# Four-layer graph network on eight cores: layer 3 with stacked split scores, values mixed for four heads at once, and a new static order

### What is the reference?

```python
h = relu(layernorm(x)); x = x + L0(h)   # one-head graph attention, 256 nodes, 256 features
h = relu(layernorm(x)); x = x + L1(h)   # four-head attention, output attention, FFN, layernorm
h = relu(layernorm(x)); x = x + L2(h)   # deg * (h Wi + b) + adj @ (h Wj)
h = relu(layernorm(x)); x = x + L3(h)   # the layer that is changed:

def _L3_gnn_ref(h, adj, Wq, bq, Wk, bk, Wv, bv, Wo, bo):     # 8 heads of 32
    q = split_heads(h @ Wq.T + bq)
    k = split_heads(h @ Wk.T + bk)
    v = split_heads(h @ Wv.T + bv)
    scale = 1.0 / np.sqrt(D_HEAD)
    scores = jnp.einsum('bhqd,bhkd->bhqk', q, k) * scale
    scores = jnp.where(mask, -jnp.inf, scores)
    attn = jax.nn.softmax(scores, axis=-1)
    out = jnp.einsum('bhqk,bhkd->bhqd', attn, v)
    out = out.transpose(0, 2, 1, 3).reshape(b, n, D_MODEL)
    return out @ Wo.T + bo
```

### What does the change do?

The three score products of a head are no longer three matmuls over 32 rows each. SyncE copies the high and low parts of queries and keys, pair of heads by pair, into two stacked tiles of 96 rows (three transfers of 128 KB inside SBUF for each pair, four pairs for each slot), and one matmul over 96 rows makes a head's scores. Stacked tiles have two buffers. The rounds run in another sequence (pairs 0 and 1 alternate, then 2 and 3), so that two rounds in a row cover four heads of one query tile. `smix` is called once for two rounds and puts four heads next to each other, each in its own 32 columns; the turned probabilities get a second buffer at the address of HH, and the values V move to the address of X. The step durations, arrival times and priorities of the scheduler are replaced, so the order on every engine is new.

```diff
+PAIRS = H3 // PAIR
...
-         "vs": ("A", 478), "score": ("P", 646), "smax": ("D", 686), "sprob": ("A", 986), "spturn": ("P", 434),
...
+         "vs": ("A", 478), "stack": ("S", 1400, 4200), "score": ("P", 240, 420), "smax": ("D", 686), "sprob": ("A", 986), "spturn": ("P", 434),
...
-FAVOUR = (0, 558512, -116344, -1212)
...
+FAVOUR = (2969623, 1058038, -116144, -117947)
...
+def round_of(h):
+
+    return h // 4 * 2 + h % 2, h % 4 // 2
+
+
+def last_round(p):
+
+    return p // 2 * 4 + 2 + p % 2
...
@@ -211,17 +221,20 @@
     add(("klo", 0), ("ks", 0))
     add(("v", 0), ("k", 0), ("qlo", 0))
     add(("vs", 0), ("v", 0))
+    for p in range(PAIRS):
+        add(("stack", p), ("klo", 0), ("score", last_round(p - 2)) if p > 1 else None)
     for h in range(H3):
-        add(("score", h), ("smax", h - 1) if h else ("klo", 0), ("spvals", h - 2) if h > 1 else None)
+        add(("score", h), ("stack", round_of(h)[0]), ("smax", h - 1) if h else None, ("spvals", h - 2) if h > 1 else None)
         add(("smax", h), ("score", h), ("smax", h - 1) if h else None, ("sprob", h - 2) if h > 1 else None)
         add(("sprob", h), ("smax", h), ("spturn", h - 1) if h else None)
-        add(("spturn", h), ("sprob", h), ("smax", h + 1) if h + 1 < H3 else None, ("smix", h - 1) if h else ("v", 0))
+        add(("spturn", h), ("sprob", h), ("smax", h + 1) if h + 1 < H3 else None, ("smix", h // 2 - 1) if h > 1 else ("v", 0))
         add(("spvals", h), ("spturn", h))
-        add(("smix", h), ("spvals", h), ("vs", 0))
+        if h % 2:
+            add(("smix", h // 2), ("spvals", h), ("vs", 0))
     add(("rinv", GATS), ("sprob", H3 - 1))
     add(("oturn", 0), ("rinv", GATS), ("spvals", H3 - 1))
     add(("oT", 0), ("oturn", 0))
-    add(("onorm", 0), ("oT", 0), ("smix", H3 - 1))
+    add(("onorm", 0), ("oT", 0), ("smix", H3 // 2 - 1))
     add(("wo", 0), ("onorm", 0))
     add(("done", 0), ("wo", 0))
...
@@ -392,8 +405,6 @@
 
         X = per_slot("X", [T, D])
         HN = per_slot("HN", [T, D])
-        HH = per_slot("HH", [K, N], f32r)
-
         def at_one_address(rounded, plain, shape):
 
             both = [], []
@@ -404,6 +415,7 @@
             return both
 
         HL, PT = at_one_address("HL", "PT", [K, N])
+        HH, PTB = at_one_address("HH", "PTB", [K, N])
         ST, MV = per_slot("ST", [T, 6]), per_slot("MV", [T, 2])
         VE, NM, RS, NMR = (per_slot(n, [T]) for n in ("VE", "NM", "RS", "NMR"))
 
@@ -429,7 +441,9 @@
         EQ = QK
         VAL = [v[:, :, :].rearrange("p (t h) n -> p t (h n)", t=T) for v in VAL]
         QH, QL, KH, KL = ([v[:, j * K:(j + 1) * K, :] for v in QK] for j in range(4))
-        VV = [v[:, 2 * K:3 * K, :] for v in ET]
+        VV = X
+        SQ, SK = ([[v[:, (2 * b + j) * K:(2 * b + j + 1) * K, :] for b in range(2)] for v in ER] for j in range(2))
+        PTS = [PT, PTB]
         SUM3 = per_slot("SUM3", [T, H3])
...
+                def stack(s, p):
+
+                    sp.wait_ge(taken[s], T_KEY)
+                    sp.wait_ge(moved[s], M_Q)
+                    if p > 1:
+                        sp.wait_ge(score_up[s], last_round(p - 2) + 1)
+                    src = QK[s][p * DH:(p + 1) * DH, :, :].bitcast(f32).rearrange("p (a o) n -> p a (o n)", o=PAIR)
+                    dst = ER[s][:, 4 * (p % 2):4 * (p % 2) + 4, :].bitcast(f32).rearrange("p (a o) n -> p a (o n)", o=PAIR)
+                    for b, cols in enumerate((slice(0, 3, 2), slice(0, 4, 3), slice(1, 3))):
+                        sp.dma_start(dst[b * DH:(b + 1) * DH, :, :], src[:, cols, :]).then_inc(stacked[p % 2][s], 16)
+
+                walk({"stack": stack, "done": store})
...
+                walk({"stack": stack, "done": store})
...
@@ -745,7 +771,8 @@
 
                     act.wait_ge(pturned[s], r + 1)
                     bank = gt_bank(s, r) if r < GATS else bankB[s]
-                    act.activation(PT[s][:, :, :], two(bank), ACT.Copy).then_inc(pvals_up[s], 1)
+                    dst = PTS[(r - GATS) % 2] if r >= GATS else PT
+                    act.activation(dst[s][:, :, :], two(bank), ACT.Copy).then_inc(pvals_up[s], 1)
 
                 def expo(s, e):
 
@@ -794,7 +821,8 @@
                 def vs(s, _):
 
                     act.wait_ge(product[s], V)
-                    act.activation(VV[s], two(bankA[s]), ACT.Copy).then_inc(moved[s], 1)
+                    act.wait_ge(xb_up[s], 3)
+                    act.activation(VV[s][:, :, :], two(bankA[s]), ACT.Copy).then_inc(moved[s], 1)
 
                 def oT(s, _):
...
-                                                       in1=mask[:, h % T, :], scale=-SCALE, scalar=3.0e38, op0=ALU.add,
+                                                       in1=mask[:, round_of(h)[1], :], scale=-SCALE, scalar=3.0e38, op0=ALU.add,
...
-                    dve.wait_ge(mixed[s], ROUNDS)
+                    dve.wait_ge(mixed[s], GATS + H3 // 2)
...
@@ -1319,36 +1347,35 @@
 
                 def score(s, h):
 
-                    if h == 0:
-                        pe.wait_ge(taken[s], T_KEY)
-                    else:
+                    pair, t = round_of(h)
+                    pe.wait_ge(stacked[pair % 2][s], 48 * (pair // 2 + 1))
+                    if h:
                         pe.wait_ge(smax_up[s], h)
                     if h >= 2:
                         pe.wait_ge(pvals_up[s], GATS + h - 1)
-                    pair, t = h // T, h % T
-                    r = pair * DH
                     for o in range(PAIR):
-                        for n, (a, b) in enumerate(((QH, KH), (QH, KL), (QL, KH))):
-                            last = pe.matmul(bankB[s][:, o * N:(o + 1) * N], a[s][r:r + DH, o, t * P:(t + 1) * P],
-                                             b[s][r:r + DH, o, :], start=(n == 0), stop=(n == 2))
+                        last = pe.matmul(bankB[s][:, o * N:(o + 1) * N], SQ[s][pair % 2][0:3 * DH, o, t * P:(t + 1) * P],
+                                         SK[s][pair % 2][0:3 * DH, o, :], start=True, stop=True)
                     last.then_inc(score_up[s], 1)
 
                 def spturn(s, h):
 
                     pturn(s, GATS + h)
 
-                def smix(s, h):
-
-                    pe.wait_ge(pvals_up[s], GATS + h + 1)
-                    if h == 0:
+                def smix(s, m):
+
+                    pe.wait_ge(pvals_up[s], GATS + 2 * m + 2)
+                    if m == 0:
                         pe.wait_ge(moved[s], M_V)
-                    pair, t = h // T, h % T
                     for j in range(T):
-                        for o in range(PAIR):
-                            d = (pair * PAIR + o) * DH
-                            r, c = d % P, d // P * N + t * P
-                            last = pe.matmul(bankA[s][r:r + DH, c:c + P], VV[s][:, j, d:d + DH], PT[s][:, j, o * P:(o + 1) * P],
-                                             start=(j == 0), stop=(j == T - 1), tile_position=(0, r))
+                        for h in (2 * m, 2 * m + 1):
+                            pair, t = round_of(h)
+                            for o in range(PAIR):
+                                d = (pair * PAIR + o) * DH
+                                r, c = d % P, d // P * N + t * P
+                                last = pe.matmul(bankA[s][r:r + DH, c:c + P], VV[s][:, j, d:d + DH],
+                                                 PTS[h % 2][s][:, j, o * P:(o + 1) * P], start=(j == 0), stop=(j == T - 1),
+                                                 tile_position=(0, r))
                     last.then_inc(mixed[s], 1)
 
                 def oturn(s, _):
```

More of the change, by code:

```diff
@@ L47 @@
 TURN = {LN0: 0, LN1: 1, LN2: 2, LN3: 3}
-STEPS = {"stats": ("D", 982), "coef": ("G", 1277), "norm": ("A", 986), "turn": ("P", 434), "hi": ("A", 478),
[1 row of a table removed]
+STEPS = {"stats": ("D", 982), "coef": ("G", 1597), "norm": ("A", 986), "turn": ("P", 434), "hi": ("A", 478),
[1 row of a table added]
          "dst": ("P", 216), "edge": ("D", 800), "leak": ("A", 520), "logit": ("D", 680), "prob": ("A", 986),
@@ L57 @@
          "up": ("P", 1725), "relu": ("A", 716), "gb": ("G", 2748, 1374), "down": ("P", 1725), "ysum": ("D", 694),
[5 rows of a table removed]
[5 rows of a table added]
          "wo": ("P", 1725), "done": ("D", 602)}
-LONG_STEPS = {("rinv", GATS): (666,), ("proj", 5): (5220,), ("vals", 0): (528,), ("vals", 5): (528,), ("rinv", 0): (314,),
-              ("expo", H1): (716,), ("elu", H1): (1548,), ("coef", LN2): (2651, 1277), ("coef", LN3): (2651, 1277)}
+LONG_STEPS = {("rinv", GATS): (666,), ("proj", 5): (5790,), ("vals", 0): (528,), ("vals", 5): (528,), ("rinv", 0): (314,),
+              ("expo", H1): (716,), ("elu", H1): (1548,), ("coef", LN2): (2971, 1597), ("coef", LN3): (2971, 1597)}
 HOP = {"PA": 220, "PD": 289, "PG": 224, "AD": 152, "AP": 262, "AG": 170, "DP": 256, "DA": 135, "DG": 155,
-       "GA": 75, "GD": 167}
+       "GA": 75, "GD": 167, "DS": 250, "PS": 250, "SP": 250}
 SETUP = -1
@@ L85 @@
```

(35 more changed lines are left out.)

### What does the profiler show before the change?

How to read it: one execution, slowest core, us unless ns; L and a number is a source line. 1 busy time by engine, 2 the same in 40 slices (tenths; PEclk the granted TensorE clock), 3 DMA queues, 4 the chain that set the end, 5 groups by cost and what they waited for, 6 DMA issues and landing times.

```text
span 281.8 us, 5321 instructions; the slowest of 8 cores (276.1 to 281.8 us)
## 1 busy us (share of the span) xinstructions
PE 246.4 (87%) x1729; PEld 212.4 (75%) x1729; DVE 200.8 (71%) x684; ACT 185.4 (66%) x484; POOL 86.7 (31%) x160
## 2 busy tenths in 40 slices
PE   1095888699999778999999997999989999999985
PEld 1084776488888567999889976998777998888763
DVE  1285699989999999998774587869677665445342
ACT  1264896454988878778734564466767767889850
POOL 3041149502024241222674456575333300000000
PEclk9999899889999999999999999999999999999999
DMA  5899830000000000000000000000000000010012
GB/s 134 184 247 337 177 79 0 1 3 0 0 0 3 0 0 3 1 0 2 0 0 2 1 0 2 1 0 2 1 3 0 2 0 2 2 40 2 0 40 74
DMA packets 8247, 9.52 MB, mean 34 GB/s; under 512 B 536, under 2 KB 7708, under 8 KB 8092
## 3 DMA queue, kind: packets, MB, share of 16 engines
q1 hardware_dynamic: 8220, 9.18, 12.2%
HBM read 8.13 MB, written 1.05 MB: 33 GB/s over the span
## 4 chain that ended last, share of the span: by engine, by line
PE 47%; DVE 19%; issue 8%; ACT 8%; DMA 4%; DVEq 4%; SPq 4%; POOL 4%; POOLq 1%; ACTq 0%
PE bankA L1145 8%; PE bankB L1332 7%; PE bankB L1145 7%; PE bankB L1230 6%; PE bankA L1350 4%; DMA X<-in_x 4%; DVE LG L944 4%; SPq L545 3%; DVE LG L935 3%; PE bankB L1370 3%; PE bankB L1243 2%; DVE EL L814 2%; PE bankA L1265 2%; ACT PR L727 2%; DVE PR L981 2%
## 5 line engine op out<-in xcount | busy, mean ns | idle before, releaser
L748 ACT ACTIVATE PT<-bankB 128x512 f32<-128x512 f32 x48 | 26.9, 596 | 12.8 <-PE bankB L1230 12.7
L646 POOL TENSOR_TENSOR QK<-EL,ER 128x256 fp32r<-128x256 f32 x24 | 19.6, 839 | 43.5 <-ACT ER L769 43.5
L1230 PE MATMUL bankB<-ident,PR 128*128 128x128 f32 x192 | 27.5, 278 | 3.9 <-ACT PR L727 1.9
L727 ACT ACTIVATE PR<-LG,NMX 128x256 f32<-128x256 f32 x48 | 23.9, 504 | 6.4 <-DVE NMX L944 6.4
L1230 PEld LDWEIGHTS bankB<-ident,PR 128*128 128x128 f32 x192 | 21.1, 141 | 7.8 <-ACT PR L727 2.4
L944 DVE CUSTOM_DVE_ANT_0 LG<-LG,LK 128x256 f32<-128x256 f32 x48 | 23.5, 532 | 1.0 <-ACT LK L719 0.8
L1332 PE MATMUL bankB<-QK 32*128 32x256 f32 x192 | 24.1, 293 | 0.1
L1332 PEld LDWEIGHTS bankB<-QK 32*128 32x128 f32 x192 | 20.1, 184 | 4.2 <-issue 3.5
L696 ACT ACTIVATE HN<-X,NMR,RS 128x256 f32<-128x256 f32 x32 | 17.5, 594 | 8.3 <-POOL NMR L615 8.1
L610 POOL TENSOR_TENSOR NM<-zero,MV 128x2 f32<-128x2 f32 x20 | 4.6, 231 | 56.4 <-DVE MV L904 56.4
L1083 DVE CUSTOM_DVE_ANT_0 LK<-bankB,mask 128x256 f32<-128x256 f32 x32 | 12.0, 422 | 10.7 <-PE bankB L1332 10.4
(11 more groups left out here) (225 smaller groups left out, 763.2 us busy)
## 6 DMA issues: line engine op xcount, KB each, us to landing
X<-in_x SPq DMA_DIRECT2D x4, 256.0 KB, 10.4
ET<-in_L_gnn_W_heads SPq DMA_DIRECT2D x4, 256.0 KB, 8.4
ET<-in_L_gnn_a_heads SPq DMA_DIRECT2D x1, 1024.0 KB, 12.9
ET<-in_L_gnn_W_out SPq DMA_DIRECT2D x1, 1024.0 KB, 13.4
out_dram<-ET SPq DMA_DIRECT2D x4, 256.0 KB, 2.2
VAL<-in_L_gnn_W SPq DMA_DIRECT2D x1, 512.0 KB, 9.6
LK<-in_adj SPq DMA_DIRECT2D x1, 256.0 KB, 2.9
VAL<-in_L_gnn_W SPq DMA_DIRECT2D x1, 256.0 KB, 4.2
```

The lines of the kernel that those rows point to most:

```text
L646: ins = pool.tensor_tensor(EQ[s][:, c * H1 + e, :], EL[s][:, c, :], ER[s][:, e * K + c, :].bitcast(f32), ALU.subtract)
L727: ins = act.activation(PR[s][:, t, :], LG[s][:, t, :], ACT.Exp, bias=NMX[s][:, t:t + 1], scale=-1.0, accum_out=SUM[g % 2][s][:, t:t + 1])
L748: act.activation(PT[s][:, :, :], two(bank), ACT.Copy).then_inc(pvals_up[s], 1)
L1230: last = pe.transpose(bank[:, j * N + t * P:j * N + (t + 1) * P], PR[s][:, t, j * P:(j + 1) * P], ident[:, :])
```

### How fast was the old version?

| what | value |
|---|---|
| measured time | 284.63 us (284.43 to 285.93) |
| span of the profiled execution, slowest core | 281.8 us (cores 276.1 to 281.8) |
| TensorE busy | 246.4 us, 87% |
| VectorE busy | 200.8 us, 71% |
| ScalarE busy | 185.4 us, 66% |
| GpSimd busy | 86.7 us, 31% |
| VectorE busy from 40 to 120 us | 74.3 of 80 us |
| mean granted TensorE clock, slowest core | 0.988 |
| read of the accumulator behind each ScalarE exponential of layer 3 | 0.20 us |
| the four transposes of a layer-3 round in the chain of waits (at 236.27 us) | 0.59 us |
| store of a slot's output, 256 KB, issue to landing | 2.2 us |

### What was predicted before the run?

Layer 3 was taken as bound by TensorE: 16.0 us off scores and 7.5 off mixing make 23.5, of which ScalarE's limit lets 16 to 17 through. Forecast 268 us, 8 times in 10 between 258 and 276.

### Did it help?

New time over old: 0.9593, so faster.

The kernel after takes 274.27 us (median of 4 runs, 271.79 to 274.53) against 284.67 us before (4 runs): a ratio of 0.9593, 95% interval 0.9534 to 0.9653, or 10.4 us less. The forecast was 268 us, with 258 to 276 us as its range. In some executions, of the kernel before too, a few cores have a lower granted clock and the time is longer, so ratios here are formed from the undisturbed executions and need not be the quotient of two medians.

A forecast was written before the change was run, and what follows sets the result against it.

The forecast's parts named there:

- TensorE bounds layer 3, and fewer matmuls make it faster: Layer 3: TensorE sets the pace almost without a gap from 206 us; dropping 128 score matmuls is worth 16.0 us.
- The saving on TensorE: TensorE's busy time in layer 3: scores save 16.0 us and mixing 7.5 us, 23.5 us together, from 246.4 to about 223.
- Not all would come through, and about two thirds would: Whole kernel: of TensorE's 23.5 us saving, about two thirds, 16 to 17 us, shortens the time.
- ScalarE was said to become the limit at 2.0 us a round: Layer 3, slots together: exponentials, accumulator reads and a copy need 2.0 us a round, 64 us for 32 rounds, against TensorE's 1.1.
- Only the new order can help: Against the ScalarE limit: starting layer 3 of the first slots earlier, under stages where ScalarE has room; no size of its own.
- The transfers are hidden: 48 added transfers inside SBUF: a set of three takes 2 to 4 us, hidden behind the other three slots.
- The strongest way to the other side: All layers: the new order stalls TensorE some 28 us, giving about 289 us; slower by over 0.5% had chance 0.06.

### Why was the prediction right in the time and wrong in its sum?

**The main cause.** The kernel became 10.4 us faster (274.3 for 284.7 us) because TensorE, which set the pace of all of layer 3 before and of most of it after, lost 13.8 us of busy time (246.4 to 232.6 us on the slowest profiled core), of which 4.3 us came back as idle time (35.4 to 39.7 us). This is the net of two large effects. In the new order the new layer-3 code is worth 23.8 us: the old code in that order takes 298.1 us. The new order costs the old code 13.4 us (298.1 for 284.7 us), since it pulls apart matmul steps that used to stand together: TensorE is busy 11 to 14 us longer for the same matmuls. Neither half gains by itself: the new code in the old order takes 284.7 us, ratio 1.0005 with an interval of 0.9962 to 1.0047.

**TensorE bounds layer 3, and fewer matmuls make it faster: right for most of it.** With three 32-row matmuls for a head's scores put back and nothing else changed, one core (core 3) took 283.9 us against 267.6 us in the kernel after at nearly the same clock (0.982 and 0.986), 16.3 us for 19.9 us more of TensorE's busy time. The slowest cores of that kernel took some 10 us more, at a clock of 0.94, in each execution, so it was measured at 297.7 us.

**The saving on TensorE was said to be 23.5 us, from 246.4 to about 223: wrong, it was 13.8.** This is the term that was mis-sized. It was made from the busy time of a group divided by its count, 0.125 us a score matmul and 0.47 us a mixing step, and it left out what the new order does to TensorE. These prices are averages over an order in which the same step of two or three slots often ran back to back: one round of scores took 0.90 us, two 1.25, three 1.60. In the new order few steps stand so. A matmul over 96 rows costs 0.23 us on average (14.8/64), not 0.125, though a pair takes 0.24 us where its neighbours are full-height matmuls; the mixing costs 0.68 us a call (10.9/16) on average, not 0.47. Scores saved 9.3 us in place of 16.0, mixing 4.1 in place of 7.5, and the transposes, which nobody changed, cost 1.9 us more.

**Not all would come through, and about two thirds would: the share was right, with luck in it.** Of 13.8 us, 9.5 us of span came through, 69%. But the share was a guess that rested on a ScalarE limit of the wrong size (next step), and the time landed in the range because two effects of 23.8 and 13.4 us, neither of them in the sum, came out near to it. It missed the forecast gain of 16.7 us because what the share was applied to was too large.

**ScalarE was said to become the limit at 2.0 us a round, 64 us for the 32 rounds: right in kind for some 22 us, wrong in size.** The durations of an exponential (0.50 us) and of its accumulator read (0.19 us) were added up, but they overlap. ScalarE in the kernel after (timeline: start us, us):

```profile
228.07 0.50 ACT L765 ACTIVATE PR<-LG,SMX 128x256 f32<-128x256 f32 x1
228.47 0.19 ACT L765 ACTIVATION_READ_ACCUMULATOR PR<-LG,SMX 128x1 f32 x1
228.56 0.50 ACT L765 ACTIVATE PR<-LK,SMX 128x256 f32<-128x256 f32 x1
```

One starts every 0.49 us, and a copy takes 0.48 us in the chain, so a round needs 1.46 us and all 32 need 47 us. From 225.4 to 247.3 us the chain of waits of the slowest core does stay on ScalarE, where before it was TensorE's throughout. With the accumulator reads of layer 3 left out (ScalarE busy 4.4 us less) the kernel took 272.0 us, 2.3 us less than 274.3. The intervals do not quite tell that from nothing; by size it is what ScalarE would give back in that stretch alone (28 reads of 0.07 us).

**"Only the new order can help": right, and more than was thought.** With the old tables kept, the new code's saving turned into waiting in full: TensorE busy 234.6 us and idle 47.5 us, the time 284.7 us. As the prediction has it, the first slot is through earlier in the new order (its output is formed at 233.1 us, with the old tables at 239.3). The prediction did not see that the order has a price too, the 13.4 us above.

**The transfers are hidden: mostly right.** They land in 2.4 us each (median), and TensorE is idle for them 1.5 to 2.3 us in all. With all 48 left out (and one 32-row matmul for each head) the kernel took 275.7 us, not less than 274.3; but those matmuls made TensorE 4.6 us busier, so a gain of up to that size could hide behind them. The prediction gave the issuing no price. Each issue takes SyncE 0.6 us, and on seven of eight cores the chain of waits runs through that queue and a transfer around 223 us.

**The strongest way to the other side was a badly fitting order at 289 us.** It did not come in this kernel, but it is a real risk of this size: with only the slot offsets swapped the new code took 289.7 us (new tables, old offsets) and 318.1 us (old tables, new offsets, with the clock at 0.91 to 0.92).

**What stays open.** Which property of the new order lets the new code keep its saving. With it the four slots' outputs are formed at 233, 260, 267 and 269 us, with the old tables at 239, 255, 268 and 279 us, so there the last slot runs alone for some 10 us, with TensorE's clock at 0.61 in the last 12 us and its idle time at 5.2 of them. The two kernels in which code and order belong together end with two slots side by side (277 and 278 us in the kernel before), the two with code and order crossed do not (282 and 294 us for the old code in the new order). That this is the cause is argued from the traces; the two runs on the offsets changed the layers before as well and did not settle it.

### What carries over to other kernels?

Price a matmul step by how it stands in the order, from the chain of waits, not by busy time over count. One round of scores took 0.90 us here and three rounds together 1.60 us, so a new order that pulls them apart has a price, and a sum that has only the new code in it misses that. Where the order of several work streams is static, code and order are one change: try a new step in the old order and the new order on the old code before crediting either, since here the halves gave 0 and +13.4 us and the whole -10.4 us. And add up spacings from start to start, not durations, before calling another engine the next limit.

### What did the hardware show that was not expected?

- **Matmuls over 32 rows overlap when rounds on different rows stand together, and not otherwise.** Six on the same 32 rows took 0.90 us. Six more behind them on other rows added 0.35 us (12 took 1.25, 18 took 1.60), 0.058 us each; six more on the same rows added 0.72 us (12 took 1.62, in the kernel with three 32-row matmuls put back), 0.12 us each. That is also what each of 12 full-height matmuls of 256 columns takes in the chain of the kernel before:

```profile
222.84 1.44 PE bankA L1145 x12
...
230.71 1.63 PE bankB L1145 x12
```

The Trainium skill, "TensorEngine Tiling (Array Packing)", section "Key Properties", says that different tiles work in parallel, and the rows agree.

- **A passage between forms of matmul costs 0.15 to 0.19 us.** The second of the two rows above stands behind a mixing call (32 columns), the first behind full-height transposes: 1.63 for 1.44 us. A lone pair of matmuls over 32 rows takes 0.43 us between full-height ones and a pair over 96 rows 0.24 us; behind a mixing call the pair over 96 rows takes 0.43 us too. Four transposes take 0.59 us behind a round over 32 rows and 0.44 us behind full-height matmuls. A round of six fits the same sum, six times 0.12 and 0.18. The Trainium skill says in the same section that switching the tiling mode drains TensorE; these rows fit that, but no run here takes the drain by itself.

- **Sixteen mixing matmuls in four column groups take 0.57 to 0.59 us, as long as eight in two (0.56 us), in either sorting.**

- **TensorE's clock can fall to 1.2 GHz while the profile has it busy throughout.** Core 7 of the kernel with three 32-row matmuls, in windows of 4 us (PE busy first, PEclk third from the end):

```profile
248.00:252.00 4.00, 4.00 (x32) 3.23 (x28) 2.01 (x12) 2.92 (x9) 0.00 (x0) 1.00 0.27 58
252.00:256.00 4.00, 4.00 (x31) 3.06 (x29) 1.25 (x9) 2.79 (x10) 0.00 (x0) 0.52 0.21 45
```

The granted clock goes from 1.00 (2.4 GHz) to 0.52 in the second window and 0.50 (1.2 GHz) in the next two, with 4.00 of 4.00 us busy before it. Core 3 of the same execution stayed at 1.00 in this stretch; core 7 took 298.9 us and core 3 took 283.9. The Trainium skill, "TensorE: Matmul & The Clock Gate", section "What's actually happening", says that activity releases a throttle that is the default. Here the clock fell while the profile had TensorE busy throughout, so a full busy row alone does not tell that the clock holds; why one core fell and the other did not these rows don't show. In each of the four executions of this kernel one to four cores had a mean clock of 0.94 to 0.95 and took some 10 us more than the rest.
